# Attention stage in even order: block work spread over four chunks, low parts of the scores halved between two engines

### What is the reference?

```python
def attn(x):                       # after a layernorm without weights
    Q, K, V = (split_heads(x @ W.T + b) for W, b in ((Wq, bq), (Wk, bk), (Wv, bv)))
    Z = einsum('bhsp,bhsn->bhspn', V, K)
    Y = einsum('bhtn,bhtpn->bhtp', Q, cumsum(Z, axis=2))
    return merge_heads(Y) @ Wo.T + bo

def ffn(h):                        # 4 experts, hidden size 512
    g = softmax(layer_norm(h, rn_g, rn_b) @ router_w.T)
    w, idx = top_k(g, 2); w = w / (w.sum(-1, keepdims=True) + 1e-8)
    hid = relu(layer_norm(einsum('bsd,edh->bseh', h, w1), ln_g, ln_b))
    out = einsum('bseh,ehd->bsed', hid, w2)
    return layer_norm(sum_k(take(out, idx) * w), on_g, on_b)

x = x + 0.5 * ffn(layernorm(x))
x = x + attn(layernorm(x))
x = x + 0.5 * ffn(layernorm(x))
```

### What was edited?

The number of groups whose low part POOL makes goes from three to two (NG_POOL), and VectorE makes the other two. The keys of a block are now projected before its queries, in a call of their own: transposed rows and keys in the first chunk of the block before, queries in the second, transposed keys and values in the third; the rows are normalised a block earlier than before and turned at the end of the fourth chunk. VectorE makes the low part of the queries in the third chunk, and the scaled values last in it. Its `token_out`, which adds a finished token tile of the first mixture to X, moves from between masks 1 and 2 to behind `mask_kv`. The extras move by one or two chunks and mostly to the end of a chunk's order: the routing begins at chunk 8, and 2 tiles a chunk of the first eight routed and 3 of the second are scattered. The first mixture takes the start of this over (statistics of block 1, keys in place of queries of block 0). The projection function `projected(n, k)` is the loop body of the former `queries_keys`, with the waits of k = 0 and k = 1 changed over.

```diff
     HPC = P // HD
+    NG_POOL = 2
     NG = D // HD // 4
...
+        ROW_AT = 8
+        LOGITS_IN = [ROW_AT + 3 + TO * (o + 1) - 1 for o in range(GO)]
+        MOVES = (2, 3)
...
-        def router_in(c):
-            return row_in(c - 2)
+        def leaving(c):
+            return GT + c if 0 <= c < GT else None
         def moves_in(c):
             for o, at in enumerate(LOGITS_IN):
-                if at + 3 <= c < at + 3 + TO // 2:
-                    t = 2 * GT + TO * o + 2 * (c - at - 3)
-                    return t, t + 1
+                k = MOVES[o] * (c - at - 3)
+                if 0 <= k < TO:
+                    t = 2 * GT + TO * o
+                    return range(t + k, t + min(k + MOVES[o], TO))
             return ()
...
+                for g in range(NG_POOL):
                     score_low(0, g)
-                for n in range(NBLK):
-                    last = n == NBLK - 1
-                    for t in range(TB):
-                        c = n * TB + t
-                        if t == 0 and not last:
-                            rs(n + 1)
-                        for g in range(NG - 1):
-                            if not (last and t == TB - 1):
-                                score_low(c + 1, g)
-                            if t == 2 and g == 0 and not last:
-                                key_low(n + 1)
-                        if t == 1 and not last:
-                            add_bias(n + 1)
-                        add_state(c)
-                        if c < GT:
-                            gather(GT + c)
-                        if 1 <= c <= GT:
-                            token_rstd(GT + c - 1)
-                        if quad_in(c) is not None:
-                            quad_rstd(quad_in(c))
-                        if quad_in(c - 1) is not None:
-                            quad_again(quad_in(c - 1))
-                        for i in moves_in(c):
-                            scatter(i)
+                for c in range(NT):
+                    n, t = c // TB, c % TB
+                    if t == 1 and n + 2 < NBLK:
+                        rs(n + 2)
+                    for g in range(NG_POOL):
+                        if c + 1 < NT:
+                            score_low(c + 1, g)
+                        if t == 1 and g == 0 and n + 1 < NBLK:
+                            key_low(n + 1)
+                    if t == 0 and n + 1 < NBLK:
+                        add_bias(n + 1)
+                    add_state(c)
+                    if quad_in(c - 1) is not None:
+                        quad_rstd(quad_in(c - 1))
+                    if quad_in(c - 3) is not None:
+                        quad_again(quad_in(c - 3))
+                    if leaving(c - 2) is not None:
+                        token_rstd(leaving(c - 2))
+                    if leaving(c) is not None:
+                        gather(leaving(c))
...
                 wait(dve, a_s, NG * c + (g + 1))
-                if g < NG - 1:
-                    wait(dve, a_sl, (NG - 1) * (c - 1) + (g + 1))
+                if g < NG_POOL:
+                    wait(dve, a_sl, NG_POOL * (c - 1) + (g + 1))
                 else:
-                    wait(dve, a_sll, c)
+                    wait(dve, a_sll, (NG - NG_POOL) * (c - 1) + (g - NG_POOL + 1))
                 dve.scalar_tensor_tensor(out=sm[:, g], in0=bank[g][:, :].rearrange("p (j t) -> p j t", j=4),
                                          scalar=S_SHIFT, in1=causal[:, :].unsqueeze(1).to_broadcast([P, 4, P]),
                                          op0=ALU.mult, op1=ALU.mult).then_inc(a_sm, 1)
-            def last_score_low(c):
-                wait(dve, a_sh, NG * c + NG)
+            def score_low(c, g):
+                wait(dve, a_sh, NG * c + (g + 1))
                 wait(dve, a_y, c - 1)
-                dve.tensor_tensor(shl[:, c % 2, 1, NG - 1], sm[:, NG - 1], shl[:, c % 2, 0, NG - 1],
-                                  ALU.subtract).then_inc(a_sll, 1)
+                dve.tensor_tensor(shl[:, c % 2, 1, g], sm[:, g], shl[:, c % 2, 0, g], ALU.subtract).then_inc(a_sll, 1)
...
                     mask_scores(0, g)
-                last_score_low(0)
-                for n in range(NBLK):
-                    last = n == NBLK - 1
-                    for t in range(TB):
-                        c = n * TB + t
-                        more = c + 1 < NT
-                        if t == 0 and not last:
-                            x_stats(n + 1)
-                        if more:
-                            mask_scores(c + 1, 0)
-                            mask_scores(c + 1, 1)
-                        if 2 <= c <= GT + 1:
-                            token_out(GT + c - 2)
-                        if c > 0:
-                            wait(dve, a_wo, c)
-                            if octet_in(c, 0) is not None:
-                                logits(octet_in(c, 0))
-                            if octet_in(c, 2) is not None:
-                                place(octet_in(c, 2))
-                            update_x(c - 1)
-                        if more:
-                            mask_scores(c + 1, 2)
-                            mask_scores(c + 1, 3)
-                        if quad_in(c - 1) is not None:
-                            quad_factors(quad_in(c - 1))
-                        if not last:
-                            if t == 1:
-                                hT_low(n + 1)
-                            if t == 2:
-                                ktok_low(n + 1)
-                            if t == 3:
-                                value_low(n + 1)
-                        if more:
-                            last_score_low(c + 1)
-                        mask_kv(c)
-                        if t == 1 and not last:
-                            query_low(n + 1)
-                        if t == 2 and not last:
-                            values(n + 1)
-                        if 1 <= c <= GT:
-                            token_sum(GT + c - 1)
-                        if row_in(c) is not None:
-                            row_low(row_in(c))
-                        if quad_in(c) is not None:
-                            quad_norm(quad_in(c))
-                        if octet_in(c, 1) is not None:
-                            choose(octet_in(c, 1))
-                        if c == LOGITS_IN[-1] + 2:
-                            tables(2)
-                        if c == LOGITS_IN[-1] + 4:
-                            positions(2)
-                            gates(2)
+                for g in range(NG_POOL, NG):
+                    score_low(0, g)
+                for c in range(NT):
+                    n, t = c // TB, c % TB
+                    more, next_block = c + 1 < NT, n + 1 < NBLK
+                    if more:
+                        mask_scores(c + 1, 0)
+                        mask_scores(c + 1, 1)
+                    if t == 0 and next_block:
+                        hT_low(n + 1)
+                    if c > 0:
+                        wait(dve, a_wo, c)
+                        if octet_in(c, 0) is not None:
+                            logits(octet_in(c, 0))
+                        if octet_in(c, 2) is not None:
+                            place(octet_in(c, 2))
+                        update_x(c - 1)
+                    if more:
+                        mask_scores(c + 1, 2)
+                        mask_scores(c + 1, 3)
+                    if t == 2 and next_block:
+                        query_low(n + 1)
+                        ktok_low(n + 1)
+                    if t == 3 and next_block:
+                        value_low(n + 1)
+                    if more:
+                        for g in range(NG_POOL, NG):
+                            score_low(c + 1, g)
+                    mask_kv(c)
+                    if t == 0 and n + 2 < NBLK:
+                        x_stats(n + 2)
+                    if leaving(c - 3) is not None:
+                        token_out(leaving(c - 3))
+                    if leaving(c - 1) is not None:
+                        token_sum(leaving(c - 1))
+                    if quad_in(c - 2) is not None:
+                        quad_factors(quad_in(c - 2))
+                    if row_in(c - 1) is not None:
+                        row_low(row_in(c - 1))
+                    if quad_in(c) is not None:
+                        quad_norm(quad_in(c))
+                    if octet_in(c, 1) is not None:
+                        choose(octet_in(c, 1))
+                    if c == LOGITS_IN[-1] + 2:
+                        tables(2)
+                    if c == LOGITS_IN[-1] + 4:
+                        positions(2)
+                        gates(2)
+                    if t == 2 and next_block:
+                        values(n + 1)
...
-                for n in range(NBLK):
-                    last = n == NBLK - 1
-                    for t in range(TB):
-                        c = n * TB + t
```

(209 more changed lines are left out.)

1 line of the change is left out of this document (removed).

### What did one profiled run look like?

One profiled execution on the slowest core, in us unless ns is written; L12 is line 12 of the kernel. 1 busy time (PEld: TensorE's weight loads), 2 busy tenths in 40 slices (PEclk: granted clock), 3 DMA queues, 4 the chain that ended last, 5 costly groups with the idle time before them and its releaser, 6 DMA issues. The chain is left out here.

```text
span 1182.3 us, 26382 instructions
## 1 busy us (share of the span) xinstructions
PE 894.7 (76%) x8282; PEld 688.3 (58%) x8282; DVE 817.5 (69%) x2160; ACT 514.3 (43%) x982; POOL 625.6 (53%) x695
## 2 busy tenths in 40 slices
PE   1543799969998977777686778877689999999700
PEld 1432588848887845454444455544478877888600
DVE  5567766767786668776868777687557675778435
ACT  2643465324444454444454546532256433444311
POOL 4155326533564456757666668748224571555373
PEclk9866799989999998788888889897689999999955
DMA  8152745744665211101121111102544666666343
GB/s 285 14 188 95 200 108 169 160 143 112 156 162 126 82 36 30 28 26 46 28 45 37 27 38 55 37 19 95 154 110 127 162 179 141 175 158 164 99 138 111
DMA packets 187258, 126.03 MB, mean 107 GB/s; under 512 B 122229, under 2 KB 177017, under 8 KB 186745
## 3 DMA queue, kind: packets, MB, share of 16 engines
q1 hardware_dynamic: 173858, 89.72, 29.4%
q0 software_dynamic: 12288, 33.57, 9.6%
q10 hardware_dynamic: 984, 1.07, 0.3%
HBM read 50.89 MB, written 47.19 MB: 83 GB/s over the span
## 5 line engine op out<-in xcount | busy, mean ns | idle before, releaser
L602 POOL TENSOR_TENSOR stds<-vare,expo 128x4 f32<-128x4 f32 x76 | 80.5, 1059 | 200.6 <-DVE vare L920 199.9
L1903 PE MATMUL bank<-w2all,area 128*128 x608 | 166.7, 274 | 6.4 <-DMA w2all<-w_kept 4.8
L1888 PE MATMUL bank<-area,w1h 128*128 128x256 f16 x608 | 168.1, 276 | 0.0
L1889 PE MATMUL bank<-area,w1h 128*128 128x256 f16 x608 | 167.9, 276 | 0.0
L1890 PE MATMUL bank<-area,w1l 128*128 128x256 f16 x608 | 167.6, 276 | 0.0
L1904 PE MATMUL bank<-w2all,area 128*128 x608 | 166.3, 273 | 0.0
L1905 PE MATMUL bank<-w2all,area 128*128 x608 | 166.3, 273 | 0.0
L934 DVE SCALAR_TENSOR_TENSOR area<-bank,area 128x512 f16<-128x512 f32 x152 | 104.5, 688 | 78.3 <-ACT area L1458 77.8
L1458 ACT ACTIVATE area<-bank 128x512 f16<-128x512 f32 x152 | 90.0, 592 | 132.0 <-PE bank L1890 131.7
L594 POOL DMA_INDIRECT slots_in<-area,spos x96 | 104.4, 1088 | 73.9 <-DVE spos L855 48.2
L727 POOL TENSOR_TENSOR area<-area 128x512 f16<-128x512 f32 x96 | 118.2, 1252 | 46.4 <-ACT area L1663 46.2
(11 more groups left out here) (280 smaller groups left out, 2323.9 us busy)
## 6 DMA issues: line engine op xcount, KB each, us to landing
area<-slots_in SPq DMA_DIRECT2D x76, 256.0 KB
slots_out<-area SPq DMA_DIRECT2D x152, 128.0 KB, 2.5
X<-in_L_attn_x_dram SPq DMA_DIRECT2D x8, 512.0 KB, 9.7
slots_in<-zrow SPq DMA_DIRECT2D x16, 256.0 KB
area<-area SPq DMA_DIRECT2D x256, 16.0 KB
out_dram<-X SPq DMA_DIRECT2D x32, 128.0 KB, 2.1
area<-slots_in SPq DMA_TRANSPOSE x152
area<-in_L_ffn_w_dram SPq DMA_DIRECT2D x4, 512.0 KB, 11.6
```

The costliest lines, as they stand in the source:

```text
L1888: pe.matmul(o, w1h[c][m][:, bass.ds(e, 1), :], a[:, c], start=(c == 0), stop=False)
L1889: pe.matmul(o, w1h[c][m][:, bass.ds(e, 1), :], a[:, KC + c], start=False, stop=False)
L1903: pe.matmul(o, Rh[:, p % 2, k, rows], w2h[k][:, bass.ds(e, 1), :], start=(k == 0), stop=False)
```

### How long did it take before?

| what | before |
|---|---|
| time, median of 3 (range) | 1183.63 us (1181.94 to 1187.44) |
| profiled execution, its span | 1184.09 us, 1182.3 us |
| PE, PEld busy | 894.7, 688.3 us |
| VectorE (DVE) busy | 817.5 us |
| ScalarE (ACT) busy | 514.3 us |
| POOL busy | 625.6 us |
| 440 us that hold the attention (400 to 840): PE, DVE, ACT, POOL busy | 331.0, 325.2, 205.5, 286.0 us |
| granted clock of PE, 400 to 440 us, then 440 to 820 us | 1.00, then between 0.67 and 1.00 |

### Did it help?

Ten runs of each kernel: 1144.5 us after (1137.06 to 1149.76), 1188.26 us before (1180.24 to 1195.24). The profiled execution took 1142.64 us, its span 1140.9 us.

The account below looks back on a forecast made before the run. No attention engine is full; a chain between engines, lengthened by the next block's work, sets a chunk's length. Terms -24 - 8 + 7 + 3, about -22 us, shaded to -19, gave 1165 us, range 1146 to 1184.

Parts of the forecast that it names:

- the block work: Attention, next block's rows, keys and queries spread over chunks: 3 to 4 us of waits go per block, 21 to 28 us less.
- the token tile's last step: Attention, VectorE: no longer ahead of masks 2 and 3 in 16 chunks; a third of its 24 us back, 8 us.
- the second low part on VectorE: Attention, third group's low part from POOL to VectorE: 22 us more busy time, perhaps a third on the path, 7 us.
- the later scatters: Last routed tiles' scatters end with the last chunk, so the second mixture may start some 3 us later.
- The first chunk of a block: Attention: takes rows and keys and gets longer, for which the sum of -22 us was shaded to -19.
- The rival: VectorE already holds ordinary chunks' chain: all 22 us paid, half the gain missing, 1192 us; slower by over 0.5% 0.12.

### Why the prediction had the direction and missed the size

**The main cause.** The kernel got 44 us faster (ratio 0.9628), and the largest single part of that, 15 to 22 us, came because VectorE's last step of a token tile, `token_out`, no longer stands between masks 1 and 2 of a chunk's scores. With that call alone moved behind `mask_kv`, the old kernel took 1164.36 us, ratio 0.9813: 22 us. With it alone put back between the masks, the new kernel took 1154.84 us and lost 15 us of its gain. The other parts, each alone on the old kernel: the block work spread over four chunks 14 us, the later routing 13 us, halved low parts 11 us, the weighting of tokens ahead of the projection copies on ScalarE 8 us. They overlap and don't add up: the extras as a whole (the work on token tiles and the routing) gave 28 us where their three parts, this step among them, sum to 44.

**The step that failed.** The prediction added up four terms: 24 us less for the block work, 8 us less for the token tile's last step, 7 us more for the second low part on VectorE, 3 us more for the later scatters. The extras' new places were thus worth 5 us in the sum. Measured, they gave 28 us alone and 25 us on top of the block work. The term for the last step was priced at a third of the instruction's own busy time, and what waits behind it was left out; the routing and the order on ScalarE had no gain in the sum at all. The low part had the wrong sign, and the block work, the largest term, was too big. The direction was right, but the weights in the sum were not, so the right direction confirms little of it.

How the step holds the chain is seen in the timeline of the kernel before, with PE's and the queues' rows left out:

```profile
545.92 0.69 DVE L1325 SCALAR_TENSOR_TENSOR area<-bank,causal 128x512 f32<-128x512 f32 x1 [0.60 <-PE bank L1990]
...
546.53 0.48 DVE L961 SCALAR_TENSOR_TENSOR area<-area,amv,ong 128x256 f32<-128x256 f32 x1
...
547.86 0.60 POOL L608 TENSOR_TENSOR ars<-ave,nhalf 128x1 f32<-128x1 f32 x1
548.40 2.28 POOL L727 TENSOR_TENSOR area<-area 128x512 f16<-128x512 f32 x2
548.56 2.42 DVE L965 SCALAR_TENSOR_TENSOR X<-area,ars,X 128x256 f32<-128x256 f32 x1 [1.55 <-issue]
550.90 0.41 DVE L1338 TENSOR_TENSOR X<-bank,X 128x256 f32<-128x256 f32 x1
551.23 1.27 DVE L1325 SCALAR_TENSOR_TENSOR area<-bank,causal 128x512 f32<-128x512 f32 x2
551.94 0.63 ACT L1663 ACTIVATE area<-area 128x512 f16<-128x512 f32 x1 [4.66 <-DVE area L1325]
```

Mask 1 ends at 546.6. VectorE makes the first instruction of the step (L961), then waits 1.55 us. The profile names no releaser, but the code waits there for POOL's rstd, the reciprocal of the token's standard deviation, which ends at 548.46. The second instruction, L965, of 0.48 us when undisturbed, then runs 2.42 us: it starts 0.16 us after POOL's two subtractions and ends 0.3 us after them. Masks 2 and 3 start at 551.2, and ScalarE, which has their high parts and the copy of the outputs behind them, has waited 4.66 us. The timeline after has only the short update of X between the masks:

```profile
531.44 1.29 DVE L1328 SCALAR_TENSOR_TENSOR area<-bank,causal 128x512 f32<-128x512 f32 x2
...
532.64 0.41 DVE L1340 TENSOR_TENSOR X<-bank,X 128x256 f32<-128x256 f32 x1
532.97 1.28 DVE L1328 SCALAR_TENSOR_TENSOR area<-bank,causal 128x512 f32<-128x512 f32 x2
...
533.69 1.23 ACT L1665 ACTIVATE area<-area 128x512 f16<-128x512 f32 x2 [0.30 <-DVE area L1328]
...
535.57 0.41 DVE L1345 SCALAR_TENSOR_TENSOR area<-bank,sameh 128x256 f32<-128x256 f32 x1
...
535.90 0.47 DVE L964 SCALAR_TENSOR_TENSOR area<-area,amv,ong 128x256 f32<-128x256 f32 x1
...
536.41 0.49 DVE L968 SCALAR_TENSOR_TENSOR X<-area,ars,X 128x256 f32<-128x256 f32 x1
```

In these two chunks ScalarE waits 0.30 and 4.66 us; from 440 to 660 us its waits for masks fell from 63.8 to 51.1 us with the step's place alone changed. The step comes after `mask_kv` (L1345), when POOL mostly adds a state or waits: L968 takes 729 ns on average instead of 1497. The Trainium skill, SBUF — State Buffer, Who interferes with whom, says that a VectorE instruction with two SBUF inputs contends with a GpSimd (POOL) instruction that reads SBUF, that this is an exclusive lock, and that the order of issue decides who blocks. By that rule L965 (a token row and X, both in SBUF) is held when POOL's subtraction has started first, and the masks (scores in PSUM) never are. The trace of the kernel before agrees, 420 to 840 us: the 12 of L965 that started during one of POOL's subtractions took 1834 ns on average, the other 4 took 485; 7 of L961 that started ahead of one kept their 477 ns; and the masks took 682 ns beside one (25 times) and 680 beside no instruction of POOL (24 times).

The hold is not the whole cost. The step and its waits put 37.3 us ahead of masks 2 and 3 in 16 chunks (31.5 busy, 5.8 idle), of which about 16 us are the hold. What the same place would cost without the hold was not isolated. But the held time is not what came back: with the step's place alone changed, VectorE was busy 817.0 us over the whole kernel against 817.5, since other instructions were held in its stead, and the kernel was 22 us faster. And the new kernel with three low parts on POOL again, where the step took 35.9 us behind `mask_kv`, took 1144.7 us, which can't be told apart from the new kernel's 1144.5.

**Point by point.**

- Spreading the block work, priced at 21 to 28 us (3 to 4 a block, in seven blocks): right in kind, too big. Alone it gave 14 us (ratio 0.9880). Of the two waits behind the price, VectorE's for the queries went (21.3 us before), ScalarE's for the projections stayed (19.9 us, 20.3 before), and VectorE's wait for the weighting of token tiles grew from 6.3 to 24.9 us, since the weighting stood behind the projection copies on ScalarE. The first chunk of a block got longer, as the prediction said: from `mask_kv` of the fourth chunk to that of the first of the next block it is 10.3 us on average, 9.4 before.
- The token tile's last step, priced at 8 us, a third of the 24 us of its second instruction: 22 us alone, and 15 us when put back into the new kernel. The price was a share of its busy time. It left out the step's first instruction (7.6 us) and the idle time in it (5.8 us), and that ScalarE's high parts, the outputs and all that follows them wait behind masks 2 and 3. A sign of the hold stood in the profile of the kernel before: 1497 ns for 128 x 256 elements, beside an instruction of the same size at 476.
- The second low part on VectorE, priced at 22 us of busy time and 7 us on the path: the wrong sign in the old order. Halving alone made the old kernel 11 us faster (ratio 0.9907). I had read rightly that VectorE's subtraction of 1.65 us was mostly waiting for POOL, but did not ask what one subtraction less on POOL does to that wait. From 420 to 840 us, 32 of them took 54.7 us with three groups on POOL, 64 took 60.0 us with two: 5.3 us more, not 22. In the new order what it is worth isn't told apart from nothing: without it 0.9669, with it 0.9628, with intervals that overlap.
- The second mixture, priced to start 3 us later: right in kind, short in size. From the last `mask_kv` to the end it is 9.9 us more after, and 8.2 us more with the routing alone moved. POOL's last scatter starts at 829.27 before, level with the last `mask_kv` at 829.49, and at 787.20 after, 9 us behind it at 778.22.
- Left out of the sum: the order on ScalarE (8 us alone; VectorE's wait for the weighting went from 6.3 to 0.1 us), and the later routing, which gave 13 us net of that tail. Its quads' factors stood behind mask 3 among POOL's subtractions, with 1076 ns for an instruction on four elements that takes 162 elsewhere. That these collisions make the routing's whole gain was not isolated.
- The rival, that VectorE already holds the chain in ordinary chunks, so that more work for it costs and the time is 1192 us: it didn't come about. VectorE was 75% busy from 460 to 640 us, part of that held by POOL, and is 93% busy after; the chain did wait for VectorE (ScalarE waited 63.8 us for masks from 440 to 660 us), but for the place of a step and not for its load.

No run isolates the clock's part. PE's granted clock, a mean over its two levels (1.2 and 2.4 GHz, 0.5 and 1.0), was 0.81 in the same 180 us before and 0.92 after; the 64 matmuls of 512 columns with the rows' high parts went from 429 to 402 ns, and PE's busy time over the whole span fell by 23 us. With the step's place alone changed, the clock of those 180 us was 0.88. Over whole executions it was 0.882 to 0.888 before, and stayed at 0.88 to 0.89 with the halving, the later routing or ScalarE's order alone, so nothing shows a clock's part in those gains. It was 0.886 to 0.892 with all the extras in their new places, 0.890 to 0.896 with the step's place or the block work alone, and 0.894 to 0.907 in the kernel after; there it may be part of the gain.

### What carries over to other kernels?

Read a chunk's order on the engine that feeds the others, and look at what stands between the instructions that feed them: side work goes behind the last of them, even if it is short. Price such a move by who waits behind the instruction, not by its busy time: here the busy time of VectorE stayed and the kernel got 22 us faster. An instruction whose mean is two or more times that of another of its size (here 1497 beside 476 ns) may be held; see in the timeline what the other engine runs at its start, and expect the hold to fall on another instruction when this one moves. When work goes from one engine to the other, ask what the first engine's shorter list does to the waits of the second. The sum of two engines' waits (41.6 us here) doesn't tell what an order that removes them gives: the block work gave 14, since one wait stayed and a third grew.

### What did the runs show of the hardware?

VectorE instructions with both inputs in SBUF were held when they started during one of POOL's subtractions, and the held time counts as busy: in the kernel before, 420 to 840 us, 14 of VectorE's own subtractions took 2389 ns beside one, 12 took 1428 ns beside other instructions of POOL, and 6 that ran beside none took 678. Masks, with one input in PSUM, took 682 and 680 ns. Seven instructions of 128 x 256 elements that started ahead of a POOL subtraction kept their 477 ns. Moving one such instruction cut it from 1497 to 711 ns, but VectorE's busy time over the whole kernel stayed (817.5 and 817.0 us): the hold fell on others. Instructions on four elements were held too (1076 against 162 ns), so small work was no safer beside POOL than large.
